# The recurrence stage of a four-stage fusion model, moved from 93 token rows to 128 feature rows

## The edit

Receptances are multiplied with the weights as the stationary operand, so that two batch rows' 64 features lie on 128 partitions and 186 tokens along the free axis. The two sums over time take the key or key-value tile as stationary operand and leave the same layout. Denominator, reciprocal and product then work on 128 x 186 instead of 93 x 256, and their result goes to the output multiply as it is: the transpose of the quotients and ScalarE's copy of it are gone. Keys and values of a group get one bank and are read by one exponential and one copy instead of two each. VectorE still centres and scales; it takes statistics for group i+5 and scales group i+3 in the step of group i. The orders of all four engines in the stage, the entry from the experts' stage and the exit to the last one are new; the exit has one step t(NG) more. The last stage uses other PSUM banks.

```diff
@@ -1477,194 +1488,246 @@
-    er = k.sb("t_exp_r", [T, 2, GB, D])
-    den = k.sb("t_den", [T, GB, D])
-    inv = k.sb("t_inv", [T, GB, D])
-    rw = k.sb("t_rw", [T, 2, GB, D])
-    rt = k.sb("t_rwt", [128, 2, 2 * T])
-    KVR, SUM, RT, OUT, XB = 0, 2, 4, 5, 6
+    er = k.sb("t_exp_r", [128, 2, 2 * T])
+    den = k.sb("t_den", [128, 2 * T])
+    inv = k.sb("t_inv", [128, 2 * T])
+    rw = k.sb("t_rw", [128, 2, 2 * T])
+    KV, R, SUM, XB, OUT = 0, 2, 4, 6, 7
...
+    terms = [(1, k.hi["kvra"]), (1, k.lo["kvra"]), (0, k.hi["kvrb"]), (0, k.lo["kvrb"])]
+
+    def key_or_value(p, which):
+
+        return bank[KV + p][0:T, :].rearrange("p (b n e) -> p b n e", b=GB, n=2)[:, :, which, :]
     def tensor(pe):
+        def columns(g, p):
+            if not exists(g):
+                return
+
+            wait(pe, s_xt, g)
+            n.turn(pe, g, p, k.half(XB))
...
+        def keys_values(g, p):
+            if not exists(g):
+                return
+            pe.wait_ge(s_xt, g + 1)
+
+            wait(pe, s_raw, g - 1)
+            wait(pe, s_v, g - 1)
+            for b in range(GB):
+                for m, (at, w) in enumerate(terms):
+                    last = nc.tensor.matmul(bank[KV + p][0:T, b * 128:(b + 1) * 128], xt[:, p, b, at:at + T],
+                                            w[:, 0:2 * D], start=m == 0, stop=m == 3)
+            last.then_inc(s_kvm, 1)
+
+        def receptances(g, p):
+            if not exists(g):
+                return
+            pe.wait_ge(s_xt, g + 1)
+
+            wait(pe, s_er, g - 1)
+            batches = xt[:, p, :, :].rearrange("p (s h) t -> p h s t", h=2)
+            for m, (at, w) in enumerate(terms):
+                for h in range(2):
+                    last = nc.tensor.matmul(bank[R + p][h * D:(h + 1) * D, 0:2 * T], w[:, 2 * D:3 * D],
+                                            batches[:, h, :, at:at + T], start=m == 0, stop=m == 3)
+            last.then_inc(s_rm, 1)
+
         def sums(g, p):
             if not exists(g):
                 return
             pe.wait_ge(s_kv, g + 1)
 
             wait(pe, s_rw, g - 1)
-            nc.tensor.matmul(bank[SUM + p][0:T, 0:GB * D], k.time[:, :], kv[:, p, :, :].rearrange("p b e -> p (b e)"),
-                             start=True, stop=True)
-            nc.tensor.matmul(bank[SUM + p][0:T, GB * D:2 * GB * D], k.c("tri")[0:T, :],
-                             ek[:, p, :, :].rearrange("p b e -> p (b e)"), start=True, stop=True).then_inc(s_sum, 1)
-
...
-                for m, (at, w) in enumerate(terms):
-                    last = nc.tensor.matmul(bank[KVR + b // 2][0:T, b % 2 * 3 * D:(b % 2 + 1) * 3 * D],
-                                            xt[:, p, b, at:at + T], w[:, :], start=m == 0, stop=m == 3)
...
-        def turn_quotients(g, p):
+            for m, (x, w) in enumerate(((kv, k.time[:, :]), (ek, k.c("tri")[0:T, :]))):
+                for s in range(2):
+                    last = nc.tensor.matmul(bank[SUM + p][:, (2 * m + s) * T:(2 * m + s + 1) * T],
+                                            x[:, p, 2 * s:2 * s + 2, :].rearrange("p b e -> p (b e)"), w,
+                                            start=True, stop=True)
+            last.then_inc(s_sum, 1)
...
+        def output(g, p):
             if not exists(g):
                 return
             pe.wait_ge(s_rw, g + 1)
...
-            for s in range(2):
-                last = nc.tensor.transpose(bank[RT][:, s * T:(s + 1) * T],
-                                           rw[:, p, 2 * s:2 * s + 2, :].rearrange("p b e -> p (b e)"),
-                                           k.c("ident")[0:T, 0:T])
-            last.then_inc(s_rtr, 1)
...
             for s in range(2):
-                last = nc.tensor.matmul(bank[OUT][0:T, s * 128:(s + 1) * 128], rt[:, p, s * T:(s + 1) * T],
+                last = nc.tensor.matmul(bank[OUT][0:T, s * 128:(s + 1) * 128], rw[:, p, s * T:(s + 1) * T],
                                         k.c("wo"), start=True, stop=True)
...
-        def steps(i, p, multiplied=False):
-            q = 1 - p
-            if not multiplied:
-                multiply(i + 2, p)
-            sums(i + 1, q)
-            turn_quotients(i, p)
-            output(i, p)
-            if exists(i + 3):
-
-                wait(pe, s_xt, i + 3)
-                n.turn(pe, i + 3, q, k.half(XB))
-
-        return multiply, steps
-
...
         def steps(i, p):
             q = 1 - p
-            if exists(i):
-                act.wait_ge(s_rtr, i + 1)
-
-                wait(act, s_out, i - 1)
-                nc.scalar.activation(rt[:, p, :], bank[RT][:, 0:2 * T], ACT.Copy).then_inc(s_rt, 1)
...
-                wait(act, s_clip, g - 1)
-                for b in range(2):
-                    act.wait_ge(s_kvr, 2 * g + b + 1)
-                    nc.scalar.activation(raw[:, p, 2 * b:2 * b + 2, :], kvr(b, 0), ACT.Exp, scale=1.0 / WS1).then_inc(s_raw, 1)
-                    nc.scalar.activation(er[:, p, 2 * b:2 * b + 2, :], kvr(b, 2), ACT.Exp, scale=-1.0 / WS1).then_inc(s_er, 1)
-                    nc.scalar.activation(v[:, p, 2 * b:2 * b + 2, :], kvr(b, 1), ACT.Copy, scale=1.0 / WS1).then_inc(s_v, 1)
-            if exists(i + 3):
-                act.wait_ge(n.tr, i + 4)
-
-                wait(act, s_kvr, 2 * (i + 2))
-                nc.scalar.activation(xt[:, q, :, 1:TE], k.turned(XB), ACT.Copy).then_inc(s_xt, 1)
-            n.high_by_scalar(act, i + 4, p)
-
+            keys_values(i + 2, p)
+            receptances(i + 2, p)
+            sums(i + 1, q)
+            columns(i + 3, q)
+            output(i, p)
+
+        return steps, columns, keys_values, receptances, sums
...
+            nc.scalar.activation(er[:, p, :], bank[R + p][:, 0:2 * T], ACT.Exp, scale=-1.0 / WS1).then_inc(s_er, 1)
...
+            nc.scalar.activation(raw[:, p, :, :], key_or_value(p, 0), ACT.Exp, scale=1.0 / WS1).then_inc(s_raw, 1)
...
+        def steps(i, p):
+            q = 1 - p
+            exp_receptances(i + 1, q)
+            columns(i + 2, p)
+            high(i + 3, q)
+            exp_keys(i + 2, p)
+            copy_values(i + 2, p)
...
         def steps(i, p):
-            n.root(pool, i + 4, p)
-            if exists(i + 2):
-                g = i + 2
-                pool.wait_ge(s_clip, g + 1)
-                pool.wait_ge(s_v, 2 * g + 2)
-
-                wait(pool, s_sum, g - 1)
-                nc.gpsimd.tensor_tensor(kv[:, p, :, :], ek[:, p, :, :], v[:, p, :, :], ALU.mult).then_inc(s_kv, 1)
-            n.low(pool, i + 4, p)
-
-        return steps
+            root(i + 4, p)
+            multiply(i + 1, 1 - p)
+            low(i + 3, 1 - p)
...
+        def denominators(g, p):
+            if not exists(g):
+                return
+            dve.wait_ge(s_sum, g + 1)
+            dve.wait_ge(s_er, g + 1)
+
+            wait(dve, s_inv, g)
+            nc.vector.scalar_tensor_tensor(den[:, :], er[:, p, :], 1.0, bank[SUM + p][:, 2 * T:4 * T], ALU.add,
+                                           ALU.mult).then_inc(s_den, 1)
+
+        def inverses(g, p):
+            if not exists(g):
+                return
+            dve.wait_ge(s_den, g + 1)
+
+            wait(dve, s_rw, g)
+            nc.vector.reciprocal(inv[:, :], den[:, :]).then_inc(s_inv, 1)
+
+        def quotients(g, p):
+            if not exists(g):
+                return
+            dve.wait_ge(s_inv, g + 1)
+
+            wait(dve, s_out, g - 1)
+            nc.vector.tensor_tensor(rw[:, p, :], inv[:, :], bank[SUM + p][:, 0:2 * T], ALU.mult).then_inc(s_rw, 1)
...
         def steps(i, p):
             q = 1 - p
-            sums = bank[SUM + q][0:T, :].rearrange("p (w b e) -> p w b e", w=2, b=GB)
-            n.stats(dve, i + 4, p)
-            n.aggregate(dve, i + 4, p, (0,))
-            n.centre(dve, i + 4, p)
-            n.aggregate(dve, i + 4, p, (1,))
-            if exists(i + 1):
-                g = i + 1
-                dve.wait_ge(s_sum, g + 1)
-                dve.wait_ge(s_er, 2 * g + 2)
-
-                wait(dve, s_inv, g)
-                nc.vector.scalar_tensor_tensor(den[:, :, :], er[:, q, :, :], 1.0, sums[:, 1], ALU.add, ALU.mult).then_inc(s_den, 1)
-            n.aggregate(dve, i + 4, p, (2,))
-            if exists(i + 1):
-                g = i + 1
-                dve.wait_ge(s_den, g + 1)
-                wait(dve, s_rw, g)
-                nc.vector.reciprocal(inv[:, :, :], den[:, :, :]).then_inc(s_inv, 1)
-            clip(i + 2, p)
-            n.scale(dve, i + 4, p)
-            if exists(i + 1):
-                g = i + 1
-                dve.wait_ge(s_inv, g + 1)
-
-                wait(dve, s_rtr, g - 1)
-                nc.vector.tensor_tensor(rw[:, q, :, :], inv[:, :, :], sums[:, 0], ALU.mult).then_inc(s_rw, 1)
-            if exists(i):
-                dve.wait_ge(s_out, i + 1)
-                nc.vector.tensor_tensor(k.H[:, group(i), :], k.H[:, group(i), :],
```

(213 more changed lines are left out.)

54 lines of the change are left out of this document (23 added, 31 removed).

## The computation

```python
xx = jnp.pad(x, ((0, 0), (1, 0), (0, 0)))[:, :-1]
xk = x * time_mix_k + xx * (1.0 - time_mix_k)     # the same for xv, xr
k = jnp.exp(jnp.clip(xk @ Wk, -60.0, 30.0))
v = xv @ Wv
r = xr @ Wr
sum_k = jnp.cumsum(k, axis=1)
kv = k * v
W = jnp.where(d >= 0, time_w[...], 0.0)
wkv = jnp.einsum('tu,buc->btc', W, kv)
rwkv = jax.nn.sigmoid(r) * wkv / sum_k
return rwkv @ Wo
...
h = h + _L0_attn_ref(_layernorm(h), ...)
h = h + _L0_ffn_ref(_layernorm(h), ...)      # 8 experts, the best 2 count
h = h + _L1_attn_ref(_layernorm(h), ...)     # the recurrence above
h = h + _L1_ffn_ref(_layernorm(h), ...)      # shared MLP and 4 experts
```

## Baseline

| what | value |
|---|---|
| median of 3 runs | 1068.63 us (1065.71 to 1069.45) |
| the profiled execution | 1069.56 us, span in the trace 1067.8 us |
| busy over the span: TensorE matmuls, VectorE, ScalarE, GpSimd | 89%, 83%, 71%, 46% |
| mean granted TensorE clock | 0.972 of full speed |
| recurrence stage, first to last reciprocal | 700.7 to 844.4 us |

### Its profile

The page is one execution under the profiler, slowest core; times in us unless marked ns, Lnnn a source line. Parts: engine busy times, 40 slices in busy tenths (PEclk is TensorE's granted clock), DMA queues, the critical chain, the costliest instruction groups (busy, mean ns, idle before and its releaser), DMA issues.

```text
span 1067.8 us, 38755 instructions
## 1 busy us (share of the span) xinstructions
PE 950.6 (89%) x11908; PEld 738.2 (69%) x11908; DVE 884.5 (83%) x3328; ACT 755.4 (71%) x1971; POOL 489.2 (46%) x946
## 2 busy tenths in 40 slices
PE   3699888888988999999999999977777799999997
PEld 1366666655666888999999999856666556666664
DVE  0878999998996878888788888699999788888885
ACT  0488888888875888888787887734444467777774
POOL 1656666666652233333333333255555444445442
PEclk9599999999987999999999999999999899999999
DMA  5800000000001322223222232200000000000000
GB/s 196 262 7 7 2 1 0 0 0 0 1 2 31 89 59 69 76 58 86 58 66 79 58 85 62 60 1 1 0 0 1 1 10 16 15 16 15 14 15 20
DMA packets 17988, 41.15 MB, mean 39 GB/s; under 512 B 5190, under 2 KB 8806, under 8 KB 17126
## 3 DMA queue, kind: packets, MB, share of 16 engines
q1 hardware_dynamic: 17344, 40.17, 13.0%
q10 hardware_dynamic: 576, 0.13, 0.1%
HBM read 36.34 MB, written 3.43 MB: 37 GB/s over the span
## 4 chain that ended last, share of the span: by engine, by line
PE 60%; ACT 14%; issue 13%; DVE 9%; DVEq 1%; DMA 1%; POOL 1%; ACTq 0%; SPq 0%; POOLq 0%
PE bank L1281 15%; PE bank L1298 14%; PE bank L1738 5%; PE bank L614 4%; PE bank L1717 3%; DVE stats L223 2%; PE bank L1748 2%; PE bank L680 2%; ACT a_q L781 2%; ACT m_wt L1214 1%; ACT a_e L810 1%; PE bank L1065 1%; PE bank L1783 1%; PE bank L405 1%; PE bank L657 1%
## 5 line engine op out<-in xcount | busy, mean ns | idle before, releaser
L1354 ACT ACTIVATE e_hidden<-bank,consts 128x372 f32<-128x372 f32 x512 | 264.5, 568 | 72.8 <-PE bank L1281 69.4
L1298 PE MATMUL bank<-e_hidden,consts 128*64 128x186 f32 x2048 | 211.5, 322 | 0.0
L1281 PE MATMUL bank<-x_columns,w_hi 128*64 128x372 f16 x1024 | 171.5, 323 | 0.0
L1281 PE MATMUL bank<-x_columns,w_lo 128*64 128x372 f16 x1024 | 171.3, 323 | 0.0
L261 POOL TENSOR_TENSOR var_eps<-variances,eps 93x4 f32<-93x4 f32 x128 | 37.5, 293 | 284.3 <-DVE variances L249 284.0
L1298 PEld LDWEIGHTS bank<-e_hidden,consts 128*64 128x64 f32 x2048 | 156.2, 137 | 7.7
L316 POOL TENSOR_TENSOR norm_parts<-normed,norm_parts 93x256 f16<-93x256 f32 x128 | 86.2, 673 | 114.6 <-DVE norm_parts L298 111.3
L265 POOL TENSOR_TENSOR rstd<-var_eps,neghalf 93x4 f32<-93x4 f32 x128 | 129.0, 1008 | 10.0
L1399 DVE SCALAR_TENSOR_TENSOR e_weighed<-bank,consts,e_weights 128x186 f32<-128x186 f32 x192 | 70.1, 407 | 44.7 <-PE bank L1298 42.4
L223 DVE BATCH_NORM_STATS2 stats<-residual 93x6 f32 (+1 forms) x512 | 86.4, 209 | 19.9 <-DMA residual<-tokens 19.5
L872 POOL TENSOR_TENSOR a_kmask<-a_k,consts 128x752 f32<-128x752 f32 x64 | 91.6, 1449 | 6.1 <-ACT a_k L770 5.6
(11 more groups left out here) (218 smaller groups left out, 2598.1 us busy)
## 6 DMA issues: line engine op xcount, KB each, us to landing
e_weights<-weights_by_expert SPq DMA_DIRECT2D x128, 186.0 KB, 3.7
pixels<-in_x SPq DMA_DIRECT2D x4, 1536.0 KB, 8.5
out<-residual SPq DMA_DIRECT2D x32, 93.0 KB
residual<-in_txt SPq DMA_DIRECT2D x2, 1232.0 KB
consts<-in_f SPq DMA_DIRECT2D x1, 2418.5 KB, 23.4
weights_by_expert<-e_wt SPq DMA_DIRECT2D x64, 5.8 KB
consts<-in_f SPq DMA_DIRECT2D x1, 500.5 KB, 3.7
residual<-tokens SPq DMA_DIRECT2D x12, 32.0 KB, 2.3
```

Source lines behind the costliest of these rows:

```text
L1281: last = nc.tensor.matmul(bank[HB + c % AHEAD][s * D:(s + 1) * D, 0:N], w[:, c * 128 + s * D:c * 128 + (s + 1) * D], xt[:, p, 0:N], start= ...
L1298: last = nc.tensor.matmul(of_pair(YB + j % 2)[s * D:(s + 1) * D, e, :], w2[:, c, :], hid[:, c % RING, s * HALF:(s + 1) * HALF], start=c % ...
L1354: nc.scalar.activation(hid[:, c % RING, :], bank[HB + c % AHEAD][:, 0:N], ACT.Gelu, bias=b1[:, c:c + 1], scale=1.0 / WS0).then_inc(s_g, 1)
```

## Expected

The prediction took VectorE to bound the recurrence stage: 0.58 us less a step (4.06 in place of 4.64) gave 18 us over 31 periods, entry and exit zero, hence 1050 us, between 1043 and 1060 us.

## Measured

Change in run time: -2.5%.

The changed kernel takes 1041.86 us (median of 4 runs, 1040.14 to 1043.57) against 1068.87 us for the kernel before in the same comparison: a ratio of 0.9753, 95% interval 0.9725 to 0.9781. That is 27 us less, and 8 us less than I forecast.

What follows compares the result with a forecast made beforehand.

Steps and rivals of the forecast that it cites:

- That VectorE sets the pace, and that what leaves TensorE and ScalarE buys nothing directly: Recurrence stage: VectorE, busy 19.62 of 20 us, paces it; removing the transpose, its copy and fused exponentials gains nothing directly.
- The three narrower instructions save 0.58 us a step: VectorE step: reciprocal 0.44 us less, denominator and quotient 0.07 us less each; 4.06 us in place of 4.64.
- The line through two lengths of a reciprocal: VectorE's reciprocal: 1.749 us for 256 elements and 0.17 for 4, about 6.27 ns an element, so 1.31 us for 186.
- The other VectorE work stays the same and only changes place: VectorE step: everything besides the three narrowed instructions was claimed unchanged, only moved, adding nothing to the 0.58 us saving.
- I give the rebuilt entry and exit zero on balance, with 3 us either way: Entry and exit of the recurrence stage: no net gain or loss, give or take 3 us.
- costs about what the earlier statistics save: Exit of the stage: one more step on the way out was to cancel the saving from statistics taken earlier.
- The strongest way to the other side, TensorE at half clock through the stage: Recurrence stage: TensorE's clock halves, its step work becomes 5.3 us, about 1090 us in all; chance of slower 0.06.
- TensorE's work was to fall to about 2.75 us a step: TensorE in the recurrence stage: perhaps 2.75 us of work a step after the change, against 3.4 us before.
- The loop from scale over high half and key exponential to clip: Tightest loop seen: three 0.42 us instructions in the last 1.4 us of a VectorE step; it should just fit.

## Review

### Why the time fell by more than was forecast

**The main cause.** The recurrence stage is paced by VectorE, before and after the change. From its first to its last reciprocal it took 143.7 us before and 119.8 us after, 23.9 of the 26.5 us by which the two profiled spans differ. About half of the gain is one instruction: with only the reciprocal put back to 256 elements per partition, and all else as changed, the kernel took 1054.8 us instead of 1041.9, and the stage 133.8 us.

**That VectorE sets the pace, and that what leaves TensorE and ScalarE buys nothing directly: right.** VectorE was busy for 19.6 of 20 us before and 20.0 of 20 after, and with the reciprocal put back to its old length its 0.44 us showed up in full in the periods of the loop.

**The three narrower instructions save 0.58 us a step: right.** Read from start to next start they save 0.61: the reciprocal 0.45 (forecast 0.44), denominator and quotient 0.16 together (forecast 0.14). The line through two lengths of a reciprocal, 4 and 256 elements, gave 1.31 us for 186; it took 1.30 us.

**"The other VectorE work stays the same and only changes place": wrong, in two parts that nearly cancel.** The batch statistics and the four small instructions behind them cost 1.12 us of a step of 4.61 us before and 0.76 us of one of 3.91 us after. The order of small instructions does have a price: putting the four back to back in the changed kernel cost 16.0 us over the stage and brought it to 1056.9 us, though not one instruction was added. How much of the 0.36 us between 1.12 and 0.76 is order is not settled, since the kernel before had a looser order than that, and about 0.1 us of its step was tied to the hardware loop: its steps took 4.60 us on average in the loop and 4.49 or 4.50 us behind it. The forecast took durations as costs and never asked which instruction waits for its neighbour. Against that, the clip went from 0.14 to 0.42 us a step. It started while GpSimd's subtraction ran (752.17 to 752.91 us) and ended at 753.05 us, 0.14 us after it; moved one place later it took 0.28 us instead of 0.49, and the kernel 1035.1 us. Net, a step is 0.70 us shorter, not 0.58. The Trainium skill bears on this part: its page "SBUF — State Buffer", section "Who interferes with whom", says that a `tensor_scalar` in a mode with two ports shares them with GpSimd and that the later of the two is blocked until the other is done. By that rule, the trace agrees: the clip is a `tensor_scalar`, and it ends 0.14 us after the subtraction it met. No row says in which mode it ran.

**"I give the rebuilt entry and exit zero on balance, with 3 us either way": this is the step that failed most.** The last three periods between reciprocals took 15.2 us before (4.50, 4.49, 6.17) and 9.4 us after (3.35, 3.62, 2.47), 5.7 us less, of which 1.7 us were in the forecast as three shorter steps. The way from there to the last stage's first addition fell by another 2.0 us and the entry by 0.8 us, while the last stage itself took 1.9 us more. Two things went from the last three periods. The first is a wait: before the change VectorE idled for 2.84 us in front of its last denominator, and TensorE's granted clock was then 1.2 instead of 2.4 GHz for most of 12 us; in the profile of the changed kernel neither is there. The second is work. Before, two of the three periods hold a group's batch statistics and small instructions, 1.02 us each; after, 0.09 us of it is left in one of the three, because all statistics are taken earlier. Two groups' worth moved ahead of the first reciprocal, into waits of VectorE at the end of the experts' stage, whose last two column copies stayed 11.29 us apart. The forecast set this saving against the extra step on the way out, "costs about what the earlier statistics save", but that way got no longer. Against the two things stand slower single instructions, such as the clip at 0.42 to 0.61 us.

Which part of the rebuilt exit removed the wait is only half settled. It is not the place of the last stage's first step alone: putting it later left the kernel before at 1069.7 us, and undoing it left the changed kernel at 1041.0 us. The half clock costs time: with that first step later in the kernel before, filling TensorE's 2.3 us wait with multiplies nobody reads kept the clock up and shortened the exit by 3.4 us against the same order without filling (1.3 us against the kernel before). But the new exit does not keep the clock up by itself. With the clip moved, with the long reciprocal and with the small instructions packed the clock fell behind the last reciprocal, and the way to the first addition took 21.8, 22.8 and 22.8 us instead of 20.7. From these profiles, most of the 2.0 us in that stretch is a clock that happened to stay up in this kernel, which no term of the forecast had; no run tested this by itself. The rest I read from the trace and did not test: before, the clip stands behind the reciprocal, so the last group's product, sums and denominator form a chain with no other VectorE work left to fill it; after, the clip opens the step.

**The strongest way to the other side, TensorE at half clock through the stage: did not happen.** TensorE's busy time rose from 14.55 to 17.52 us in 20, and the clock was granted in full in the middle of the stage. One term of this rival was wrong: TensorE's work was to fall to about 2.75 us a step, and it stayed at 3.4 us (17.52 us in 20 at 3.91 us a step), with more, smaller multiplies. Only at the entry, from 698 to 702 us, was the clock at 0.50, and there VectorE waited 1.00 us for TensorE in the first period, which took 4.92 us.

**The loop from scale over high half and key exponential to clip: it fits.** From 720 to 800 us no VectorE instruction waits for ScalarE; the clip's long 0.49 us looks like such a wait, and is not.

Of the 8 us beyond the forecast, 2.0 come from the first 28 periods (18.2 us saved where 0.58 x 28 gives 16.2), 4.0 from the last three, 2.0 and 0.8 from the way out and in, -1.9 from the last stage, and 1.7 from the point where the experts' stage ends, which varies from run to run. Together, apart from rounding, that is 8.5 us on top of the 18 us forecast, which gives the profiled 26.5.

### What to carry to other kernels

On an engine that never rests, cost an instruction by the distance to the next start, and look at each small instruction for whether it needs the one just ahead of it; putting an unrelated or a long instruction between them is worth 0.11 to 0.13 us each time here, without less work. When an order is new, lay GpSimd's timeline beside VectorE's and see which pairs now overlap. And do not book the drain of a pipelined stage as zero: here the last group's chain left VectorE idle for 2.84 us, with TensorE's clock at half behind it, and work taken out of the drain went into waits of the stage ahead, where it cost nothing.

### What the runs showed of the hardware that I had not expected

- VectorE instructions on 93x4 elements that do not need each other start 0.07 to 0.08 us apart, though each lasts 0.15 us; where one waits for the one ahead the distance is 0.19 us. Behind a reciprocal, a square whose inputs are ready costs 0.02 us. The Trainium skill's page "VectorE: DVE Perf Modes", section "The DRAIN you can't avoid", reports that for eight chained tensor copies a semaphore after each cost nothing; on these short instructions waiting for the one ahead costs 0.11 us, and the measurement decides.
- The turn of VectorE's loop shows in some orders and not in others: 4.43 and 4.61 us with the small instructions packed, 3.68 and 3.78 us with the clip later, but 3.90 or 3.91 us throughout the loop in the changed kernel, where the clip at the head of the step is waiting for GpSimd anyway. That the two waits overlap there is my reading; it was not tested by itself.
- A clip that meets a subtraction of GpSimd is delayed to its end, while the quotient, which reads one operand from PSUM and runs beside the same subtraction, keeps its 0.33 us.
